# Two attention phases of one block each, with work moved from the head of the phase into its first steps

## The chip, the cores and the metric

One core of a Trainium2 chip. The metric is device time in microseconds (us), the median of several executions, of the whole program: two attention layers and two expert layers in one launch.

## The reference

The input x is [4, 1024, 256] with a context of [4, 77, 192], all float32. Four layers follow one another, each added to its input after a layer norm:

```python
x = x + xattn(layernorm(x), ctx, Wq, Wk, Wv, Wo, bo)     # 8 heads of 64
x = x + ffn0(layernorm(x))       # each batch goes to 2 of 8 experts, F = 1024, gelu
x = x + xattn(layernorm(x), ctx, Wq1, Wk1, Wv1, Wo1, bo1) # 16 heads of 64
x = x + ffn1(layernorm(x))       # 16 experts each choose 64 tokens per batch
```

with `q = x Wq`, `k = ctx Wk`, `v = ctx Wv`, a softmax over the 77 context rows of `q k^T / 8` for each head, and `out = (softmax v) Wo + bo`. Only the two attention layers are touched.

## The kernel before, in words

`attention_phase` (line 103) runs once for each attention layer: `a0` with 8 heads and `load` set (it also loads everything and projects K and V), `a1` with 16 heads. Engines run their own instruction streams and meet by counting semaphores. A `Block` ends in a barrier of all engines.

The work is cut into passes (a batch and a group of 8 heads: 4 in `a0`, 8 in `a1`) of 8 tiles of 128 rows: 32 and 64 units. Wq and K are multiplied together beforehand into G' (`g_hi`, `g_lo`, L240), and V and Wo into V' (`v_hi`, `v_lo`, L247), with K and V placed by ACT in block-diagonal tiles (`kdiag`, `vdiag`; `place_k`, L273, and `place_v`, L279). Each float32 factor is an upper half, rounded by ACT, and a lower half, the rest, made by DVE; three products of halves make one product.

A step s does, on PE: `prep` (transposes of a normalised tile, L445), `scores` (L467), one `setup` piece for the next pass (four G' pieces, then three V' pieces of 6, 8 and 2 matrix instructions in the trace), `probs_transpose` of unit s-2 (L477) and `attend` of unit s-3 (L487). ACT makes upper halves, copies transposed probabilities (L526) and takes the exponential (L520). DVE takes maxima (L568), subtracts, sums, and makes lower halves. POOL scales probabilities and makes their lower halves. `prep` and `setup` share one PSUM bank, `misc_bank`. Each use has a number, and PE waits before it until all uses with a lower number are free:

```python
if bank is misc_bank:
    pe.wait_ge(misc_free, n)
```

Ahead of the steps stands a block of its own (L320 to L437). In it `a0` loads its inputs, PE makes the 8 projections of K and V of its own layer (L349), then the 16 of the next layer between the 7 `setup` pieces of pass 0, ACT copies and places them, DVE takes the statistics of batches 0 and 1, and POOL zeroes `kdiag` and `vdiag`. After its barrier a second block starts with the preps of units 0 and 1, then the steps. Batches 2 and 3 have their statistics taken in steps 0 to 7, two a step, and their means in steps 8 and 9.

Of the kernel before, what the change touches and what calls it, by code (L numbers as in the profile page):

```python
# [102 lines left out]
def attention_phase(pr, name, heads, kT, vT, bo_in, load=None):  # L103
# [29 lines left out]
    with ExitStack() as ctx:  # L133
# [45 lines left out]
        diag_zeroed, power_set, pad_zeroed = sem("diag_zeroed"), sem("power_set"), sem("pad_zeroed")  # L179
# [12 lines left out]
        BARE, LATE = (0, 2) if load else (B - 1, B - 1)  # L192
# [18 lines left out]
        FIRST_BANK = [pr.bank[j] for j in (4, 5, 6, 7, 0, 1, 4, 3, 2)]  # L211
        FIRST_USES = [("setup", 0, j) for j in range(SETUP)] + [("prep", u) for u in range(AHEAD)]
        uses, at = [], len(FIRST_USES)
        for s in range(UNITS):
            now = {}
            if prep_due(s + AHEAD):
                now["prep"] = (at, ("prep", s + AHEAD))
                at += 1
            if s % NT < SETUP and s // NT + 1 < PASSES:
                now["setup"] = (at, ("setup", s // NT + 1, s % NT))  # L220
                at += 1
            uses.append((now, at))

        def used_before(s):
            return uses[s - 1][1] if s else len(FIRST_USES)

# [3 lines left out]

        def first_preps():
            return [(n, use) for n, use in enumerate(FIRST_USES) if use[0] == "prep"]
# [49 lines left out]
        OWN = 2 * pairs  # L282
        NEXT = HEADS[1] if load else 0

        def next_of_setup(j):
            if j < 0:
                return range(0, NEXT // 2)
            return range(NEXT // 2 + j * NEXT // 2 // SETUP, NEXT // 2 + (j + 1) * NEXT // 2 // SETUP)

# [5 lines left out]
        def take_mean(dve, b):  # L295
            dve.wait_ge(bare_stats_done, ((b + 1 if b < LATE else B) - BARE) * NT)
# [23 lines left out]
        with nc.Block() as block:  # L320
            @block.sync
            def _(sp):
                if load:
                    x_in, ident, ctxT_in, wk_in, wv_in, wqT_in, wo_in = load

                    def halves(w):
                        return w.rearrange("(c p) n -> p c n", p=CH)

                    def batch(b):
                        return pr.x[:, bass.ts(b, NT), :], x_in[b].rearrange("(t p) d -> p t d", p=P), batch_in[b]  # L330

                    for dst, src, done in ((cT[:], halves(ctxT_in), proj_in), (wk, halves(wk_in[0]), proj_in),
                                           (wv, halves(wv_in[0]), proj_in), (w_next[:, 0], halves(wk_in[1]), next_in[0]),
                                           batch(0),
                                           (wqT, wqT_in.rearrange("(c p) n -> p c n", p=P), pr.weights_in[0]),
                                           (wo, wo_in.rearrange("(c p) n -> p c n", p=P), pr.weights_in[0]),
                                           (pr.ident[:], ident, ident_in), batch(1),
                                           (w_next[:, 1], halves(wv_in[1]), next_in[1]), batch(2), batch(3)):
                        sp.dma_start(dst, src).then_inc(done, 16)
                sp.dma_start(bo[:], bo_in.to_broadcast([P, D])).then_inc(bo_read, 16)  # L340
                if load:
                    sp.wait_ge(ident_in, 16)
                sp.wait_ge(bo_read, 16)

            @block.tensor
            def _(pe):
                def project(dst, w, j):
                    for c in range(2):
                        mm = pe.matmul(dst[:, 0:B * NC], w[:, c, bass.ts(j, P)], cT[:, c, :], start=(c == 0), stop=(c == 1))  # L349
                    mm.then_inc(proj_done, 1)  # L350

                def project_next(j):
                    for m in next_of_setup(j):
                        half, mm = divmod(m, NEXT // 2)
                        if mm == 0:
                            pe.wait_ge(next_in[half], 16)
                        pe.wait_ge(proj_copied, OWN + m - 1)
                        project(pr.bank[2 + m % 2], w_next[:, half], mm)

                if load:  # L360
                    pe.wait_ge(proj_in, 48)
                    for j in range(OWN):
                        if j >= 4:
                            pe.wait_ge(proj_copied, j - 3)
                        project(pr.bank[j % 4], wk if j < pairs else wv, j % pairs)
                    project_next(-1)

                pe.wait_ge(pr.weights_in[layer], 32)
                for j in range(SETUP):
                    if j == 0:  # L370
                        pe.wait_ge(kdiag_ready, 2)
                    if j == 2 * KD:
                        pe.wait_ge(vdiag_ready, 2)
                    if j == SETUP - 1:
                        pe.wait_ge(misc_free, 1)
                    setup(pe, FIRST_BANK[j], 0, j).then_inc(misc_written, 1)
                    project_next(j)

            @block.scalar
            def _(act):  # L380
                def project_copy(n, m, bank):
                    act.wait_ge(proj_done, m + 1 + (OWN if n else 0))
                    kv, j = divmod(m, HEADS[n] // 2)
                    dst = (pr.vT if kv else pr.kT)[n][:, j, :]
                    act.activation(dst, bank[:, 0:B * NC], ACT.Copy).then_inc(proj_copied, 1)

                if load:
                    for j in range(OWN):
                        project_copy(0, j, pr.bank[j % 4])
                    act.wait_ge(proj_copied, OWN)  # L390
                act.wait_ge(diag_zeroed, 1)
                for odd in range(2):
                    place_k(act, 0, odd)
                act.wait_ge(diag_zeroed, 2)
                for odd in range(2):
                    place_v(act, 0, odd)
                for odd in range(2):
                    place_k(act, 1, odd)
                if load:
                    for m in next_of_setup(-1):  # L400
                        project_copy(1, m, pr.bank[2 + m % 2])
                for j in range(SETUP):
                    act.wait_ge(misc_written, j + 1)
                    setup_hi(act, FIRST_BANK[j], 0, j).then_inc(misc_hi, 1)
                    for m in next_of_setup(j):
                        project_copy(1, m, pr.bank[2 + m % 2])
                for odd in range(2):
                    place_v(act, 1, odd)
                for u in range(AHEAD):
                    normalise(act, u)  # L410

            @block.vector
            def _(dve):
                dve.memset(ex[:, :, GW:PW], 0.0).then_inc(pad_zeroed, 1)
                if load:
                    for b in range(BARE, LATE):
                        for t in range(NT):
                            take_stats(dve, b, t)
                        take_mean(dve, b)
                else:  # L420
                    dve.scalar_tensor_tensor(out=pr.shift[:, 0:BARE * NT], in0=pr.mean[:, 0:BARE * NT], scalar=-1.0,
                                             in1=pr.rstd[:, 0:BARE * NT], op0=ALU.mult,
                                             op1=ALU.mult).then_inc(shift_done, BARE)
                for j in range(SETUP):
                    dve.wait_ge(misc_hi, j + 1)
                    setup_lo(dve, FIRST_BANK[j], 0, j).then_inc(misc_free, 1)

            @block.gpsimd
            def _(pool):
                pool.memset(kdiag[:], 0.0).then_inc(diag_zeroed, 1)  # L430
                pool.memset(vdiag[:], 0.0).then_inc(diag_zeroed, 1)
                pool.memset(power[:], -0.5).then_inc(power_set, 1)
                pool.wait_ge(power_set, 1)
                if load:
                    pool.memset(pr.one[:], 1.0)
                    for b in range(BARE, LATE):
                        take_rstd(pool, b)  # L437

        block = ctx.enter_context(nc.Block())

        @block.tensor
        def _(pe):
            def prep(bank, u):
                for kd in range(KD):
# [1419 lines left out]
```

## Time and profile before

| | us |
|---|---|
| three runs | 1155.73, 1158.95, 1155.79 |
| median | 1155.79 |
| profiled execution | 1153.68 |
| its span, first to last instruction | 1151.8 |

| engine | busy us | share |
|---|---|---|
| PE (TensorE matmul) | 1010.7 | 88% |
| PEld (weight load) | 928.0 | 81% |
| DVE (VectorE) | 759.6 | 66% |
| ACT (ScalarE) | 546.0 | 47% |
| POOL (GpSimd) | 532.0 | 46% |

The first attention phase has its last PE work at about 218 us, the second begins at about 622. Shares are means over stages with different limits, so the stages have to be looked at one by one. Matrix instructions are pipelined and their ends are modelled; weight loads show better when PE moved on. Float32 products appear as two matrix instructions each.

### The profile page before, as it was taken

The page shows a single profiled execution, that of the slowest core. Times are in us where ns is not written, and L with a number is a line of the kernel's source. Part 1 is how long each engine was busy: PE and PEld are TensorE (multiplying, and loading weights), DVE is VectorE, ACT ScalarE, POOL GpSimd, SP SyncE. Part 2 cuts the span into 40 slices and gives each one's busy share as a digit, 9 for nine tenths or more (in the row PEclk, how much of TensorE's full clock was granted, in tenths as well). Part 3 has the DMA queues.
Part 4 walks back from the last instruction along what each step waited for, and adds up shares of the span by engine and source line. Part 5 has one row for each costly group of instructions (what it writes and reads, how often), then busy time and mean ns, then how long its engine had stood idle before and what let it go on. Part 6 is the DMA issues. An engine that isn't in the chain of part 4 may idle for free. (4 is left out here: it accounts for less than half of the span.)

```text
span 1151.8 us, 19216 instructions
## 1 busy us (share of the span) xinstructions
PE 1010.7 (88%) x6860; PEld 928.0 (81%) x6860; DVE 759.6 (66%) x1721; ACT 546.0 (47%) x1140; POOL 532.0 (46%) x526
## 2 busy tenths in 40 slices
PE   6899999659999999999997799999999997258772
PEld 4688999438899999999997799999999993057772
DVE  2289888585667666676643687778778764748661
ACT  3466766244333243343323556667557543147551
POOL 2068768782010010010001476766667760259896
PEclk9899999879999999999999899999999998669886
DMA  9000000040220220201200000000000007347754
GB/s 279 1 1 2 1 1 1 2 146 1 74 74 1 74 74 1 73 30 44 73 1 5 1 1 1 1 1 1 1 1 1 1 1 241 109 149 199 165 114 50
DMA packets 49441, 57.61 MB, mean 50 GB/s; under 512 B 5000, under 2 KB 45520, under 8 KB 49360
## 3 DMA queue, kind: packets, MB, share of 16 engines
q1 hardware_dynamic: 43216, 48.15, 13.2%
q0 software_dynamic: 6144, 8.39, 4.4%
q8 instruction: 50, 0.82, 0.3%
q14 instruction: 31, 0.25, 0.1%
HBM read 43.95 MB, written 12.58 MB: 49 GB/s over the span
## 5 line engine op out<-in xcount | busy, mean ns | idle before, releaser
L1017 ACT ACTIVATE f0.hid<-banks,f0.b 128x512 f32<-128x512 f32 x128 | 88.3, 690 | 230.0 <-PE banks L894 224.8
L86 POOL TENSOR_TENSOR wait_carry<-one 128x1 f32<-128x1 f32 x97 | 40.1, 425 | 296.9 <-DVE f0.xn L1083 148.5
L911 PE MATMUL banks<-f0.w_hi,f0.h_hi 128*128 128x256 f32 x512 | 146.1, 285 | 0.0
L911 PE MATMUL banks<-f0.w_hi,f0.h_lo 128*128 128x256 f32 x512 | 142.9, 279 | 0.0
L911 PE MATMUL banks<-f0.w_lo,f0.h_hi 128*128 128x256 f32 x512 | 142.8, 279 | 0.0
L664 POOL TENSOR_TENSOR a1.pT_lo<-a1.pT,a1.pT_hi 128x640 fp32r<-128x640 f32 x64 | 100.7, 1573 | 84.0 <-ACT a1.pT L527 84.0
L1102 DVE CAST f0.h_hi<-f0.hid 128x512 fp32r<-128x512 f32 x128 | 56.0, 437 | 123.5 <-ACT f0.hid L1017 123.2
L894 PE MATMUL banks<-f0.xT_hi,f0.w_hi 128*128 128x512 f32 x256 | 101.1, 395 | 8.7 <-DVE f0.w_lo L1096 8.7
L894 PE MATMUL banks<-f0.xT_hi,f0.w_lo 128*128 128x512 f32 x256 | 101.3, 396 | 0.0
L894 PE MATMUL banks<-f0.xT_lo,f0.w_hi 128*128 128x512 f32 x256 | 101.0, 395 | 0.0
L911 PEld LDWEIGHTS banks<-f0.w_hi,f0.h_hi 128*128 128x128 f32 x512 | 96.2, 188 | 5.4 <-issue 1.1
L911 PEld LDWEIGHTS banks<-f0.w_hi,f0.h_lo 128*128 128x128 f32 x512 | 96.6, 189 | 3.8
L487 PE MATMUL banks<-a1.v_hi,a1.pT_hi 128*128 128x256 f32 x320 | 95.7, 299 | 1.9 <-POOL a1.pT_lo L664 1.9
L911 PEld LDWEIGHTS banks<-f0.w_lo,f0.h_hi 128*128 128x128 f32 x512 | 96.9, 189 | 0.0
L1104 DVE TENSOR_TENSOR f0.h_lo<-f0.hid,f0.h_hi 128x512 fp32r<-128x512 f32 x128 | 90.2, 705 | 4.4
L487 PE MATMUL banks<-a1.v_lo,a1.pT_hi 128*128 128x256 f32 x320 | 90.5, 283 | 0.0
L487 PE MATMUL banks<-a1.v_hi,a1.pT_lo 128*128 128x256 f32 x320 | 90.4, 282 | 0.0
L659 POOL TENSOR_TENSOR a1.ex<-a1.ex,a1.rc 128x616 f32<-128x616 f32 x64 | 78.0, 1219 | 22.0 <-DVE a1.rc L585 19.4
L467 PE MATMUL banks<-a1.g_hi,a1.xT_hi 128*128 128x308 f32 x256 | 81.4, 318 | 0.0
L467 PE MATMUL banks<-a1.g_hi,a1.xT_lo 128*128 128x308 f32 x256 | 78.3, 306 | 0.0
L467 PE MATMUL banks<-a1.g_lo,a1.xT_hi 128*128 128x308 f32 x256 | 78.0, 305 | 0.0
L664 POOL TENSOR_TENSOR a0.pT_lo<-a0.pT,a0.pT_hi 128x640 fp32r<-128x640 f32 x32 | 50.2, 1570 | 30.5 <-ACT a0.pT L527 30.4
(253 smaller groups left out, 3161.8 us busy)
## 6 DMA issues: line engine op xcount, KB each, us to landing
stage<-f_w SPq DMA_DIRECT2D x16, 1024.0 KB, 6.3
f1.raw<-f_w SPq DMA_DIRECT2D x48, 256.0 KB, 3.7
x_res<-x_in SPq DMA_DIRECT2D x4, 1024.0 KB, 11.6
xn_rows<-f1c.xn SPq DMA_DIRECT2D x4, 1024.0 KB, 5.6
out<-x_res SPq DMA_DIRECT2D x4, 1024.0 KB, 10.6
stage<-a_wqT SPq DMA_DIRECT2D x1, 1024.0 KB, 7.1
stage<-a_wo SPq DMA_DIRECT2D x1, 1024.0 KB, 9.4
a0.w_next<-a_wk SPq DMA_DIRECT2D x1, 768.0 KB, 8.6
```

The source lines that it names most:

```text
L86: ins = engine.tensor_tensor(spare, self.one[:], self.one[:], ALU.mult)
L467: mm = pe.matmul(score_bank[u % 2][:, half, :], xt[:, kd, bass.ts(t, P)], gm[:, p, kd, bass.ts(half, HALF)], start=(i == 0), stop=(i == 3 ...
L487: mm = pe.matmul(av_bank[:, 0:D], pt[:, u % 2, bass.ts(c, P)], vm[:, p, c, :], start=(i == 0), stop=(i == 3 * NCH - 1))
L659: pool.tensor_tensor(e3, e3, rc[:, u % 2, :].unsqueeze(2).to_broadcast([P, GH, NC]), ALU.mult).then_inc(mul_done, 1)
L664: pool.tensor_tensor(pT_lo[:, u % 2, :], pT[:, u % 2, :], pT_hi[:, u % 2, :].bitcast(F32), ALU.subtract).then_inc(pT_lo_done, 1)
L894: mm = pe.matmul(h_bank[i % 2][:], w1_of(wt, j, kd, f), xt[:, kd, bass.ts(c, CHK)], start=(n == 0), stop=(n == 3 * KD - 1))
L911: mm = pe.matmul(y_of(i, t), ht[:, i % RING, bass.ts(t, P)], w2_of(wt, j, f), start=(f == 0 and n == 0 and t % 2 == 0), stop=(f == FT - 1 ...
L1017: act.activation(hid[:, i % 2, :], h_bank[i % 2][:], ACT.Gelu, bias=b1[:, j, f:f + 1]).then_inc(gelu_done, 1)
L1102: dve.tensor_copy(h_hi[:, i % RING, :], hid[:, i % 2, :]).then_inc(h_hi_done, 1)
L1104: dve.tensor_tensor(h_lo[:, i % RING, :], hid[:, i % 2, :], h_hi[:, i % RING, :].bitcast(F32), ALU.subtract).then_inc(h_lo_done, 1)
```

## The change

- The two blocks of a phase become one; the barrier between them goes.
- `FIRST` now holds the four G' pieces of pass 0 and two preps. The three V' pieces of pass 0 are made after the scores of steps 0, 1 and 2, in banks 4, 5 and 6.
- In `a0` the 16 projections of the next layer are made one a step in steps 4 to 19, after the `setup` piece, in `misc_bank`; ACT's copy frees the bank.
- DVE zeroes `kdiag` in place of POOL; ACT normalises units 0 and 1 around the placements.
- Statistics of batch 1 move to steps 0 and 1, four a step, of batch 2 to steps 3 to 6, of batch 3 to steps 8 to 11.
- The order of loads changes.

```diff
-        BARE, LATE = (0, 2) if load else (B - 1, B - 1)
+        BARE, LATE = (0, 1) if load else (B - 1, B - 1)
+        STATS_AT = {1: (0, 4), 2: (3, 2), 3: (8, 2)} if load else {B - 1: (0, 1)}
...
-        FIRST_USES = [("setup", 0, j) for j in range(SETUP)] + [("prep", u) for u in range(AHEAD)]
+        NEXT = HEADS[1] if load else 0
+        NEXT_AT = 4
+        FIRST = ([(j, ("setup", 0, j), pr.bank[4 + j]) for j in range(2 * KD)]
+                 + [(2 * KD + u, ("prep", u), pr.bank[2 + u]) for u in range(AHEAD)])
...
             if prep_due(s + AHEAD):
-                now["prep"] = (at, ("prep", s + AHEAD))
+                first.append((at, ("prep", s + AHEAD), misc_bank))
+                at += 1
+            if s < len(V_USES):
+                later.append((at, ("setup", 0, 2 * KD + s), pr.bank[4 + s]))
                 at += 1
             if s % NT < SETUP and s // NT + 1 < PASSES:
-                now["setup"] = (at, ("setup", s // NT + 1, s % NT))
+                later.append((at, ("setup", s // NT + 1, s % NT), misc_bank))
                 at += 1
+            if NEXT_AT <= s < NEXT_AT + NEXT:
+                later.append((at, ("next", s - NEXT_AT), misc_bank))
+                at += 1
...
-        with nc.Block() as block:
...
-                        batch(0), wqT, wo, ident, batch(1), w_next V, batch(2), batch(3)   (after ctxT, wk, wv, w_next K)
+                        wqT, batch(0), ident, wo, batch(1), w_next K, batch(2), w_next V, batch(3)   (after ctxT, wk, wv)
...
             def misc(n, use, bank):                                  # PE
...
                 if bank is misc_bank:
-                    pe.wait_ge(misc_free, n)
+                    reach(pe, misc_free, n if n >= len(FIRST) else 0)
+                elif use[0] == "setup" and use[2] >= 2 * KD:
+                    pe.wait_ge(misc_free, use[2] - 2 * KD + 1)
...
+                elif use[0] == "next":
+                    half, m = divmod(use[1], NEXT // 2)
+                    mm = project(bank, w_next[:, half], m)
...
                     scores(s)
-                    if "setup" in uses[s][0]:
-                        misc(*uses[s][0]["setup"])
+                    for n, use, bank in after[s]:
+                        misc(n, use, bank)
...
         @block.scalar
...
                 act.wait_ge(misc_written, n + 1)
+                if use[0] == "next":
+                    half, m = divmod(use[1], NEXT // 2)
+                    act.activation((pr.vT if half else pr.kT)[1][:, m, :], bank[:, 0:B * NC],
+                                   ACT.Copy).then_inc(misc_free, 1)
+                    return
...
+                    if q == 0 and t == len(V_USES) - 1:
+                        for odd in range(2):
+                            place_v(act, 1, odd)
...
                     score_max(s)
-                    if "setup" in uses[s][0]:
-                        misc(*uses[s][0]["setup"])
-                    score_sub(s)
+                    if s < len(V_USES):
+                        score_sub(s)
+                    for n, use, bank in after[s]:
+                        misc(n, use, bank)
+                    if s >= len(V_USES):
+                        score_sub(s)
```

In the last part, DVE's, `after[s]` holds the `setup` pieces; it skips the uses named "next".

## Rows read from the trace of the kernel before

**Rows 1.** Windows: stretch, length, busy us (count) per engine, PE clock, DMA share, GB/s.
```profile
0.00:50.69 50.69, 37.20 (x135) 27.04 (x135) 12.05 (x48) 21.12 (x46) 10.01 (x15) 0.94 0.56 159
...
71.70:153.82 82.12, 79.66 (x609) 78.04 (x608) 70.44 (x172) 55.63 (x134) 61.01 (x54) 1.00 0.01 1
...
622.00:637.24 15.24, 8.61 (x39) 7.54 (x39) 4.37 (x11) 9.26 (x21) 5.99 (x6) 0.81 0.04 10
```

**Rows 2.** Timeline, head of the first phase: start, us, engine, line, operation [idle before].
```profile
19.63 0.94 ACT L273 ACTIVATE a0.kdiag<-kT 64x308 f32<-64x308 f32 x2
...
20.56 2.71 DVE L293 BATCH_NORM_STATS2 a0.bare_stats<-x_res 128x6 f32<-128x256 f32 x8 [3.31 <-DMA x_res<-x_in]
...
45.11 0.43 ACT L385 ACTIVATE vT<-banks 128x308 f32<-128x308 f32 x1 [0.61 <-PE banks L349]
...
48.63 0.38 ACT L512 ACTIVATE a0.xT_hi<-banks 128x256 fp32r<-128x256 f32 x1 [1.00 <-PE banks L445]
...
50.69 0.61 PE L467 MATMUL banks<-a0.g_hi,a0.xT_hi 128*128 128x308 f32 x1
```

**Rows 3.** Timeline, a step with a G' piece (step 11).
```profile
109.13 0.59 PEld L240 LDWEIGHTS banks<-a0.kdiag,stage 128*128 128x128 f32 x4
...
109.66 0.60 PEld L477 LDWEIGHTS banks<-ident,a0.ex 128*128 128x128 f32 x5
...
109.99 0.43 ACT L254 ACTIVATE a0.g_hi<-banks 128x308 fp32r<-128x308 f32 x1 [1.35 <-PE banks L240]
110.45 0.48 DVE L262 SCALAR_TENSOR_TENSOR a0.g_lo<-banks,a0.g_hi 128x308 fp32r<-128x308 f32 x1 [0.18 <-ACT a0.g_hi L254]
```

**Rows 4.** Timeline, the three V' pieces (steps 12, 13, 14), load and lower half.
```profile
113.91 1.19 PEld L247 LDWEIGHTS banks<-stage,a0.vdiag 128*128 128x128 f32 x6
...
116.17 0.69 DVE L267 TENSOR_TENSOR a0.v_lo<-banks,a0.v_hi 128x512 fp32r<-128x512 f32 x1 [1.13 <-ACT a0.v_hi L257]
...
119.47 1.62 PEld L247 LDWEIGHTS banks<-stage,a0.vdiag 128*128 128x128 f32 x8
...
122.16 0.69 DVE L267 TENSOR_TENSOR a0.v_lo<-banks,a0.v_hi 128x512 fp32r<-128x512 f32 x1 [1.50 <-ACT a0.v_hi L257]
...
125.44 0.33 PEld L247 LDWEIGHTS banks<-stage,a0.vdiag 128*128 128x128 f32 x2
...
126.63 0.42 DVE L267 TENSOR_TENSOR a0.v_lo<-banks,a0.v_hi 128x256 fp32r<-128x256 f32 x1
```

**Rows 5.** Timeline, score maxima of steps 4 and 20 of the first phase.
```profile
71.70 0.80 DVE L568 TENSOR_REDUCE a0.mx<-banks 128x8 f32<-128x616 f32 x1
...
153.82 0.80 DVE L568 TENSOR_REDUCE a0.mx<-banks 128x8 f32<-128x616 f32 x1
```

**Rows 6.** Timeline, head of the second phase.
```profile
622.16 1.12 POOL L430 MEMSET a1.kdiag<- 128x1232 f32 x1 [54.91 <-POOLq L719]
...
622.25 0.14 DVE L414 MEMSET a1.ex<- 128x96 f32 x1 [0.38 <-PEq L719]
...
623.31 0.94 ACT L273 ACTIVATE a1.kdiag<-kT 64x308 f32<-64x308 f32 x2 [6.66 <-POOL a1.kdiag L430]
624.40 4.00 PE L240 MATMUL banks<-a1.kdiag,stage 128*128 128x154 f32 x16 [4.23 <-ACT a1.kdiag L273]
...
637.24 0.61 PE L467 MATMUL banks<-a1.g_hi,a1.xT_hi 128*128 128x308 f32 x1
```

**Rows 7.** Timeline (first line) and windows (others, columns as in rows 1): clock.
```profile
23.02 8.18 PE L349 MATMUL banks<-a0.ctxT,a0.w_next 96*128 96x308 f32 x24 [1.81 <-ACT kT L385]
...
24.00:26.00 2.00, 2.00 (x6) 1.30 (x5) 0.29 (x3) 0.43 (x1) 1.63 (x1) 0.50 1.10 349
...
58.00:60.00 2.00, 1.02 (x6) 0.56 (x5) 1.97 (x5) 0.63 (x2) 0.81 (x1) 1.00 0.00 0
```

More of the change, by code:

```diff
@@ L178, in attention_phase @@
         bo_read = sem("bo_in")
-        diag_zeroed, power_set, pad_zeroed = sem("diag_zeroed"), sem("power_set"), sem("pad_zeroed")
+        kdiag_zeroed, vdiag_zeroed = sem("kdiag_zeroed"), sem("vdiag_zeroed")
         misc_written, misc_hi, misc_free = sem("misc_written"), sem("misc_hi"), sem("misc_free")
@@ L188, in attention_phase, with stats_of_step, means_of_step @@
         bare_rstd_done, shift_done = sem("bare_rstd_done"), sem("shift_done")
-        BARE, LATE = (0, 2) if load else (B - 1, B - 1)
+        BARE, LATE = (0, 1) if load else (B - 1, B - 1)
+        STATS_AT = {1: (0, 4), 2: (3, 2), 3: (8, 2)} if load else {B - 1: (0, 1)}
+        def stats_of_step(s):
+            return [(b, t) for b, (lo, n) in STATS_AT.items() for t in range(NT) if lo + t // n == s]
+        def means_of_step(s):
+            return [b for b, (lo, n) in STATS_AT.items() if lo + NT // n == s]
         bare_stats = sb("bare_stats", [P, B, NT, 6])
@@ L207, in attention_phase, with halved_before @@
         assert SETUP < NT
-        FIRST_BANK = [pr.bank[j] for j in (4, 5, 6, 7, 0, 1, 4, 3, 2)]
-        FIRST_USES = [("setup", 0, j) for j in range(SETUP)] + [("prep", u) for u in range(AHEAD)]
-        uses, at = [], len(FIRST_USES)
+        OWN = 2 * pairs
+        NEXT = HEADS[1] if load else 0
+        NEXT_AT = 4
+        FIRST = ([(j, ("setup", 0, j), pr.bank[4 + j]) for j in range(2 * KD)]
+                 + [(2 * KD + u, ("prep", u), pr.bank[2 + u]) for u in range(AHEAD)])
+        before, after, used = [], [], []
+        at = len(FIRST)
         for s in range(UNITS):
-            now = {}
+            first, later = [], []
             if prep_due(s + AHEAD):
-                now["prep"] = (at, ("prep", s + AHEAD))
+                first.append((at, ("prep", s + AHEAD), misc_bank))
+                at += 1
+            if s < len(V_USES):
+                later.append((at, ("setup", 0, 2 * KD + s), pr.bank[4 + s]))
                 at += 1
             if s % NT < SETUP and s // NT + 1 < PASSES:
-                now["setup"] = (at, ("setup", s // NT + 1, s % NT))
+                later.append((at, ("setup", s // NT + 1, s % NT), misc_bank))
                 at += 1
-            uses.append((now, at))
+            if NEXT_AT <= s < NEXT_AT + NEXT:
+                later.append((at, ("next", s - NEXT_AT), misc_bank))
+                at += 1
+            before.append(first)
+            after.append(later)
+            used.append(at)
         def used_before(s):
-            return uses[s - 1][1] if s else len(FIRST_USES)
+            return used[s - 1] if s else len(FIRST)
+        def halved_before(n):
+            return sum(use[0] != "next" for step in [FIRST] + before + after for m, use, _ in step if m < n)
         def vdiag_rows(lo, off):
@@ L229, in vdiag_rows @@
             return v[:, :, off:off + NC]
-        def first_preps():
-            return [(n, use) for n, use in enumerate(FIRST_USES) if use[0] == "prep"]
         def setup(pe, bank, q, j):
@@ L280, in place_v @@
                            ACT.Copy).then_inc(vdiag_ready, 1)
[L282 to L288, printed above, removed]
         def take_stats(dve, b, t):
@@ L295, in take_mean @@
         def take_mean(dve, b):
-            dve.wait_ge(bare_stats_done, ((b + 1 if b < LATE else B) - BARE) * NT)
+            dve.wait_ge(bare_stats_done, (b + 1 - BARE) * NT)
             for t in range(NT):
@@ L318, in normalise @@
                            bias=pr.shift[:, i:i + 1]).then_inc(xn_ready, 1)
-        with nc.Block() as block:
[L321 to L437, printed above, removed]
@@ L439, in attention_phase, with _, halves, batch @@
-        block = ctx.enter_context(nc.Block())
+        block = ctx.enter_context(nc.Block())
+        @block.sync
+        def _(sp):
+            if load:
+                x_in, ident, ctxT_in, wk_in, wv_in, wqT_in, wo_in = load
+                def halves(w):
+                    return w.rearrange("(c p) n -> p c n", p=CH)
+                def batch(b):
+                    return pr.x[:, bass.ts(b, NT), :], x_in[b].rearrange("(t p) d -> p t d", p=P), batch_in[b]
+                for dst, src, done in ((cT[:], halves(ctxT_in), proj_in), (wk, halves(wk_in[0]), proj_in),
+                                       (wv, halves(wv_in[0]), proj_in),
+                                       (wqT, wqT_in.rearrange("(c p) n -> p c n", p=P), pr.weights_in[0]),
+                                       batch(0), (pr.ident[:], ident, ident_in),
+                                       (wo, wo_in.rearrange("(c p) n -> p c n", p=P), pr.weights_in[0]),
+                                       batch(1), (w_next[:, 0], halves(wk_in[1]), next_in[0]), batch(2),
+                                       (w_next[:, 1], halves(wv_in[1]), next_in[1]), batch(3)):
+                    sp.dma_start(dst, src).then_inc(done, 16)
+            sp.dma_start(bo[:], bo_in.to_broadcast([P, D])).then_inc(bo_read, 16)
+            sp.wait_ge(bo_read, 16)
@@ L441, in _, with project @@
         @block.tensor
         def _(pe):
+            def project(dst, w, j):
+                for c in range(2):
+                    mm = pe.matmul(dst[:, 0:B * NC], w[:, c, bass.ts(j, P)], cT[:, c, :], start=(c == 0), stop=(c == 1))
+                return mm
             def prep(bank, u):
@@ L446, in prep, with misc @@
                 return mm
-            def misc(n, use, bank=misc_bank):
+            def misc(n, use, bank):
                 if use[0] == "prep":
+                    if load and use[1] == 0:
+                        pe.wait_ge(ident_in, 16)
                     pe.wait_ge(xn_ready, preps_before(use[1]) + 1)
+                elif use[0] == "next":
+                    if use[1] % (NEXT // 2) == 0:
+                        pe.wait_ge(next_in[use[1] // (NEXT // 2)], 16)
                 elif use[2] == 0:
@@ L455, in misc @@
                 if bank is misc_bank:
-                    pe.wait_ge(misc_free, n)
-                (prep(bank, use[1]) if use[0] == "prep" else setup(pe, bank, use[1], use[2])).then_inc(misc_written, 1)
+                    reach(pe, misc_free, n if n >= len(FIRST) else 0)
+                elif use[0] == "setup" and use[2] >= 2 * KD:
+                    pe.wait_ge(misc_free, use[2] - 2 * KD + 1)
+                if use[0] == "prep":
+                    mm = prep(bank, use[1])
+                elif use[0] == "next":
+                    half, m = divmod(use[1], NEXT // 2)
+                    mm = project(bank, w_next[:, half], m)
+                else:
+                    mm = setup(pe, bank, use[1], use[2])
+                mm.then_inc(misc_written, 1)
             def scores(u):
@@ L473, in probs_transpose @@
                 pe.wait_ge(mul_done, u + 1)
+                if u == 0:
+                    pe.wait_ge(misc_free, used[1])
                 reach(pe, pT_copied, u)
@@ L490, in attend @@
                 mm.then_inc(av_done, 1)
-            for n, use in first_preps():
-                misc(n, use, FIRST_BANK[n])
+            if load:
+                pe.wait_ge(proj_in, 48)
+                for j in range(OWN):
+                    reach(pe, proj_copied, j - 3)
+                    project(pr.bank[j % 4], wk if j < pairs else wv, j % pairs).then_inc(proj_done, 1)
+            pe.wait_ge(pr.weights_in[layer], 32)
+            for n, use, bank in FIRST:
+                if load and use == ("prep", 0):
+                    pe.wait_ge(proj_copied, OWN)
+                misc(n, use, bank)
             for s in range(STEPS):
                 if s < UNITS:
-                    if "prep" in uses[s][0]:
-                        misc(*uses[s][0]["prep"])
+                    for n, use, bank in before[s]:
+                        misc(n, use, bank)
                     scores(s)
-                    if "setup" in uses[s][0]:
-                        misc(*uses[s][0]["setup"])
+                    for n, use, bank in after[s]:
+                        misc(n, use, bank)
                 if LAG_T <= s < UNITS + LAG_T:
@@ L507, in _, with misc @@
         def _(act):
-            def misc(n, use, bank=misc_bank):
+            def misc(n, use, bank):
                 act.wait_ge(misc_written, n + 1)
+                if use[0] == "next":
[3 more added lines that the diff above has]
+                    return
                 if use[0] == "prep":
@@ L528, in probT_copy @@
                 ins.then_inc(pT_copied, 1)
-            for n, use in first_preps():
-                misc(n, use, FIRST_BANK[n])
-                normalise(act, use[1] + 2)
+            if load:
+                for j in range(OWN):
+                    act.wait_ge(proj_done, j + 1)
+                    kv, m = divmod(j, pairs)
+                    act.activation((pr.vT if kv else pr.kT)[0][:, m, :], pr.bank[j % 4][:, 0:B * NC],
+                                   ACT.Copy).then_inc(proj_copied, 1)
+                act.wait_ge(proj_copied, OWN)
+            else:
+                normalise(act, 0)
+            act.wait_ge(kdiag_zeroed, 1)
+            for odd in range(2):
+                place_k(act, 0, odd)
+            if load:
+                normalise(act, 0)
+            normalise(act, 1)
+            act.wait_ge(vdiag_zeroed, 1)
+            for odd in range(2):
+                place_v(act, 0, odd)
+            for n, use, bank in FIRST:
+                misc(n, use, bank)
+                if use[0] == "prep":
+                    normalise(act, use[1] + 2)
+            for odd in range(2):
+                place_k(act, 1, odd)
             for s in range(UNITS + LAG_T):
@@ L535, in _ @@
                 if s < UNITS:
-                    if "prep" in uses[s][0]:
-                        misc(*uses[s][0]["prep"])
+                    for n, use, bank in before[s]:
+                        misc(n, use, bank)
                     if prep_due(s + AHEAD + 2):
@@ L541, in _ @@
                         place_v(act, q + 1, t)
-                    if "setup" in uses[s][0]:
-                        misc(*uses[s][0]["setup"])
+                    for n, use, bank in after[s]:
+                        misc(n, use, bank)
+                    if q == 0 and t == len(V_USES) - 1:
+                        for odd in range(2):
+                            place_v(act, 1, odd)
                     if t in (NT - 2, NT - 1) and q + 2 < PASSES:
@@ L552, in _, with misc @@
         def _(dve):
-            def misc(n, use, bank=misc_bank):
-                dve.wait_ge(misc_hi, n + 1)
+            def misc(n, use, bank):
+                if use[0] == "next":
+                    return
+                dve.wait_ge(misc_hi, halved_before(n) + 1)
                 if use[0] == "prep":
@@ L617, in batch_mean @@
                 dve.tensor_scalar(ve[:, p, :], mv[:, p, :, 1], EPS, None, ALU.add).then_inc(ve_done, 1)
-            for n, use in first_preps():
-                misc(n, use, FIRST_BANK[n])
+            dve.memset(ex[:, :, GW:PW], 0.0)
+            if not load:
+                dve.scalar_tensor_tensor(out=pr.shift[:, 0:BARE * NT], in0=pr.mean[:, 0:BARE * NT], scalar=-1.0,
+                                         in1=pr.rstd[:, 0:BARE * NT], op0=ALU.mult, op1=ALU.mult).then_inc(shift_done, BARE)
+            dve.memset(kdiag[:], 0.0).then_inc(kdiag_zeroed, 1)
+            for b in range(BARE, LATE):
+                for t in range(NT):
+                    take_stats(dve, b, t)
+                take_mean(dve, b)
+            for n, use, bank in FIRST:
+                misc(n, use, bank)
             for s in range(STEPS):
@@ L635, in _ @@
                     residual(s - LAG_RES)
-                if s < UNITS and "prep" in uses[s][0]:
-                    misc(*uses[s][0]["prep"])
+                if s < UNITS:
+                    for n, use, bank in before[s]:
+                        misc(n, use, bank)
                 if 1 <= s <= UNITS:
@@ L642, in _ @@
                     score_max(s)
-                    if "setup" in uses[s][0]:
-                        misc(*uses[s][0]["setup"])
-                    score_sub(s)
+                    if s < len(V_USES):
+                        score_sub(s)
+                    for n, use, bank in after[s]:
+                        misc(n, use, bank)
+                    if s >= len(V_USES):
+                        score_sub(s)
                 if load and 0 <= s - ROUTER_AT < NT:
                     router_sum(s - ROUTER_AT)
-                for b in range(LATE, B):
-                    if s < NT:
-                        take_stats(dve, b, s)
-                    if s == NT + b - LATE:
-                        take_mean(dve, b)
+                for b in means_of_step(s):
+                    take_mean(dve, b)
+                for b, t in stats_of_step(s):
+                    take_stats(dve, b, t)
         @block.gpsimd
@@ L676, in rstd @@
                 pool.tensor_tensor(pr.rstd[:, bass.ts(b, NT)], ve[:, p, :], power[:], ALU.pow).then_inc(rstd_done, 1)
+            pool.memset(power[:], -0.5)
+            if load:
+                pool.memset(pr.one[:], 1.0)
+            pool.memset(vdiag[:], 0.0).then_inc(vdiag_zeroed, 1)
+            pool.wait_ge(vdiag_zeroed, 1)
+            for b in range(BARE, LATE):
+                take_rstd(pool, b)
+            pool.wait_ge(bo_read, 16)
             for u in range(AHEAD):
@@ L686, in _ @@
                     add_bo(s + AHEAD)
-                for b in range(LATE, B):
-                    if s == NT + b - LATE:
-                        take_rstd(pool, b)
+                for b in means_of_step(s):
+                    take_rstd(pool, b)
                 if finishes(s - LAG_FIN) and (s - LAG_FIN) % NT == NT - 1:
```

## The prediction

> **What bounds the kernel now.** I read the chain of waits first: it ends in the last phase (expert choice), which the change does not touch. Every phase ends in a barrier of all engines, so a microsecond gained or lost in an attention phase is carried to the end unchanged, and I only need the two attention phases. The windows view by stage comes next. The reader is to see three kinds of time in the first attention phase [rows 1]. Up to 50.69 us, where the first scores start, TensorE (PE) is busy for 37.20 us, but with work that stands ahead of every tile. From the maximum of step 4 (71.70) to that of step 20 (153.82) [rows 5] PE is busy 79.66 of 82.12 us: PE sets the pace and only 2.5 us are idle. The second attention phase has a head of 15.24 us with PE busy for 8.61. Last I read the timeline for the order of instructions inside a step, since what is new there is a wait and not an operation.
>
> **The two heads (removed).** In the old head PE makes the layer's own 8 projections, the 16 of the next layer, G', V', and then passes a barrier. The new head has its own 8 projections, the four G' pieces and two preps. ACT places K' until 19.63 + 0.94 = 20.57 [rows 2]. I let the four pieces run as in the other phase, 4.00 us for 16 instructions [rows 6], so they end at 24.6. The last upper half takes 0.43 [rows 3]: 25.0. From the first prep's upper half to the first scores it took 50.69 - 48.63 = 2.06 [rows 2]: 27.1. Gain 23.6. If the clock is at its full level in those pieces they take about half, and the gain is 25.6; if the two normalisations and V' placements that ACT now does in between push the halves back, some 2 us of it go. I take 23.6, because PE has just idled there, as before the row of 4.00.
>
> In the second phase K' is placed until 623.31 + 0.94 = 624.25, G' runs 4.00 from 624.40, then 0.43 and 2.06: 630.9 where scores began at 637.24 [rows 6]. K' now waits for a zeroing that moved from POOL to DVE, behind two short operations: between 0.14 us (DVE's 96 columns) and POOL's 1.12 for this size, plus the two [rows 6]. I take 0.3 us later than before: gain 6.0.
>
> **Steps 0 to 2 (added, both phases).** V' for pass 0 is now made after the scores of steps 0, 1 and 2. Its banks are its own, but the G' piece of the same step uses the shared bank, and `misc` waits there for all uses before it, the lower half of V' among them. The next step's prep and scores queue on PE behind that G' piece. So a step grows by the whole path from V's first weight load to the end of its lower half: 116.17 + 0.69 - 113.91 = 2.95, 122.16 + 0.69 - 119.47 = 3.38, and 126.63 + 0.42 - 125.44 = 1.61 for the short third one [rows 4]. Step 2 also gets two placements on ACT (0.94, as in [rows 2]) ahead of its copies and its exp, for which the following step's prep waits. Sum 8.9 per phase. It cannot be under PE's own share, 1.19 + 1.62 + 0.33 = 3.1 [rows 4]. It can be more: batch 1's statistics, 2.71 us of DVE [rows 2], now sit in steps 0 and 1 and I cost them at nothing, because DVE has that time while PE makes V'; without this cover they come on top, 11.6. The value is 8.9, which is the rows themselves.
>
> **Steps 4 to 19 of the first phase (moved in).** One projection a step, 16 in all. A projection costs PE 1.04 us (ACT's copies of it come 0.61 + 0.43 apart, waiting for PE only) [rows 2]: 16.6 us. The old head had the same 16, so this alone is no loss; at most 2.5 us fall into PE's idle time [rows 1].
>
> The added wait is dearer. In 14 of these steps (all but 7 and 15) a G' or V' piece of the next pass stands right ahead of the projection, in the same bank. Today PE goes on from the piece to the transposes and the attend product and meets the bank again only in the next step. Now the next instruction on PE is the projection, which waits until ACT has made the upper half and DVE the lower one, and behind it in PE's queue stand the transposes and the attend product, for which ACT, POOL and the residual wait. Nothing can pass it. For a G' piece PE would have gone on at 109.66 and the lower half ends at 110.45 + 0.48 = 110.93: 1.27 us [rows 3]. For V' it is 116.86 - (113.91 + 1.19) = 1.76 and 122.85 - (119.47 + 1.62) = 1.76, for the short one 127.05 - 125.77 = 1.28 [rows 4]. Eight G' steps, four long and two short V' steps: 8 x 1.27 + 4 x 1.76 + 2 x 1.28 = 19.8 us. DVE cannot make this shorter: in a longer step it only has more room. In steps 7 and 15 the projection waits for a prep's lower half, which is long done.
>
> Steps 4 to 19 together: 16.6 + 19.8 - 2.5 = +33.9.
>
> **The rest.** The loads are put in another order in one queue of the same bytes. The projection weights of the next layer move behind the first batches of x and are wanted only at step 4; the first batch now has 512 KB of query weights ahead of it in place of 768 KB. Cost nothing; the cover is ACT's projections, which the normalisation now waits behind. Batch 2 and 3 statistics spread over more steps, in which DVE has more room than before: nothing.
>
> **Sum.** First phase: -23.6 + 8.9 + 33.9 = +19.2. Second: -6.0 + 8.9 = +2.9. Together +22.1. The profiled execution took 1153.68 us (span 1151.8), so 1175.8 by its time; the median of the three runs shown is 2.1 above it: 1178.
>
> Low end of this case: heads 25.6 and 8.0, early steps at 3.1 each: 33.9 + 6.2 - 33.6 = +6.5, 1162. High end: heads 21.6 and 4.0, early steps 11.6 and 8.9, no idle PE time to fall into: 36.4 + 20.5 - 25.6 = +31, 1187.
>
> **Rivals.**
> The waits are covered (the other side). Place: PE in front of the projections and in front of G' in steps 0 to 2. If ACT and DVE are through with the halves when PE comes there, the 19.8 go, and so do 1.76 + 1.76 + 1.28 = 4.8 in each phase, 29.4 together: 22.1 - 29.4 = -7.3, which is 1148.5 by the median. It decides the sign once three quarters of the wait (22.1 of 29.4) are hidden. For it: ACT and DVE are both under 90% busy in these steps [rows 1]. Against it: a piece takes 0.53 us of PE and its halves end 1.80 after its start [rows 3], and no PE work stands between piece and projection. If a fair part but not all is hidden, the time comes out within 0.3% (1157).
>
> TensorE's clock falls in the new gaps. After an idle time of 1.81 us at 23.02 the granted clock was 0.50, the 1.2 GHz level, in the two microseconds from 24 [rows 7]. The new gaps before V' are 1.76. Against it: with PE busy for 1.02 of 2.00 us at 58 the clock stayed at 1.00 [rows 7], and the new steps are fuller than that. A step holds 79.66 / 16 = 5.0 us of PE work, which doubles at the lower level; with the four long V' steps hit that is +20: 1198. The Trainium skill ("TensorE: Matmul & The Clock Gate", section on depth-cycling through PSUM banks) says that a kernel that passes through PSUM banks with short TensorE pauses between its groups had its clock go back and forth. By that rule this rival is the likely case; the trace agrees with it at 24 and not at 58.
>
> **How the numbers follow.** Forecast as above 0.74; clock falls 0.12; waits covered 0.09; partly covered 0.05. Within 0.3% is about what a measurement of this kernel can tell from no change. So slower 0.86, same 0.05, faster 0.09. The forecast's own range, 1162 to 1187, holds about 7 in 10 (a tail of 0.04 lies outside); I widen it upward to part of the clock case and a little downward: 1160 to 1193.
>
> **What would show it.** In the changed profile the first scores stand near 27 us and near 631 less the start's own shift; from the score maximum of step 4 to that of step 20 it takes 82.1 + 33.9 = 116 us; PE waits in front of the projection's matmuls on the lower halves of G' and V', about 1.3 and 1.8 us at a time; and the first phase's last maximum is some 19 us later than at present. If the projections start with no idle time ahead of them, the forecast is wrong in its main term; if the maxima of steps 1 to 3 stay 4.2 us apart, it is wrong in the early steps; if the granted clock leaves 1.00 between step 4 and 19, the second rival holds.

## The result, and the profile after

The changed kernel takes 1175.44 us (median of 4 runs, 1174.3 to 1179.04) against 1157.03 of the kernel before on the same chip: ratio 1.017, 95% interval 1.0149 to 1.0192. It is slower by 1.7%, and the interval lies clear of 1. Forecast were 1178, range 1160 to 1193.

The profiled execution has a span of 1172.5 us in place of 1151.8. The score maxima (DVE's row of the line `score_max`, one a step) cut both phases into terms; a step's stretch runs from its maximum to the next:

| stretch | before | after | measured | forecast |
|---|---|---|---|---|
| to the first maximum, first phase | 54.15 | 27.72 | -26.4 | -23.6 |
| steps 0 to 3, first phase | 17.55 | 26.62 | +9.1 | +8.9 |
| steps 4 to 19 | 82.12 | 115.61 | +33.5 | +33.9 |
| step 20 to the last maximum | 49.78 | 49.79 | 0.0 | 0 |
| to the first maximum of the second phase | 437.10 | 430.64 | -6.5 | -6.0 |
| steps 0 to 3, second phase | 17.75 | 27.07 | +9.3 | +8.9 |
| step 4 to the last maximum | 280.37 | 280.37 | 0.0 | 0 |
| the rest (nearly all of it the last expert phase) | 212.98 | 214.68 | +1.7 | 0 |
| sum | | | +20.7 | +22.1 |

The forecast of the heads was to the first scores and not to the first maximum. To the first scores the first head gained 26.2 us (50.69 to 24.49). The second gained 5.25: 15.08 us from the phase's first instruction (622.16) before, 9.83 (638.55 to 648.38) after. The rest of its 6.5 lies in the scores of step 0 (1.46 us less, while the phase ahead took 0.3 more). They ran at a granted clock of 0.50 before:

```profile
637.24:640.70 3.46, 3.46 (x15) 3.46 (x14) 0.42 (x1) 0.87 (x2) 0.00 (x0) 0.50 0.00 0
```

and of 1.00 after (columns of both as in [rows 1]):

```profile
648.38:650.38 2.00, 2.00 (x15) 1.99 (x15) 0.42 (x1) 1.52 (x4) 0.00 (x0) 1.00 0.03 8
```

The windows of the changed kernel, for the stretches of [rows 1] (columns as there); the edges are the first weight load of the scores, the maxima of steps 4 and 20, and the head of the second phase up to its first scores:

```profile
0.00:24.46 24.46, 13.34 (x53) 9.86 (x54) 7.29 (x27) 10.80 (x24) 4.89 (x9) 1.00 0.99 284
54.34:169.95 115.61, 99.51 (x673) 89.59 (x672) 70.52 (x178) 62.41 (x150) 61.63 (x55) 1.00 0.00 1
638.27:648.35 10.08, 5.09 (x21) 4.88 (x22) 3.93 (x9) 6.53 (x15) 4.92 (x5) 0.66 0.04 14
```

The reader is to see the middle one: DVE and POOL do what they did before in 82.12 us, PE has 64 matrix instructions more, and 16.1 us of PE idle time stand where there were 2.5. The granted clock is 1.00 throughout.

The timeline of one step with a G' piece (step 11), which answers to [rows 3]:

```profile
105.58 0.43 ACT L277 ACTIVATE a0.g_hi<-banks 128x308 fp32r<-128x308 f32 x1 [1.34 <-PE banks L263]
106.04 0.48 DVE L285 SCALAR_TENSOR_TENSOR a0.g_lo<-banks,a0.g_hi 128x308 fp32r<-128x308 f32 x1 [0.18 <-ACT a0.g_hi L277]
106.57 0.82 PEld L363 LDWEIGHTS banks<-a0.ctxT,a0.w_next 96*128 96x128 f32 x4 [1.26 <-DVE a0.g_lo L285]
...
107.46 0.73 PEld L416 LDWEIGHTS banks<-ident,a0.ex 128*128 128x128 f32 x5
```

PE's next weight load waits 1.26 us on the lower half (1.27 was forecast), then the projection is made, and only then start the transposes that followed the G' piece at once before. With a V' piece (step 12) it is 1.88: 1.76, as forecast, to the end of the lower half (114.78) and 0.11 from there to the load. The profile names no releaser for this load, and DVE's lower half for the matrix instruction behind it:

```profile
111.83 1.19 PEld L270 LDWEIGHTS banks<-stage,a0.vdiag 128*128 128x128 f32 x6
...
114.09 0.69 DVE L290 TENSOR_TENSOR a0.v_lo<-banks,a0.v_hi 128x512 fp32r<-128x512 f32 x1 [1.12 <-ACT a0.v_hi L280]
114.89 0.19 PEld L363 LDWEIGHTS banks<-a0.ctxT,a0.w_next 96*128 96x128 f32 x1 [1.88 <-issue]
114.92 0.50 PE L363 MATMUL banks<-a0.ctxT,a0.w_next 96*128 96x308 f32 x1 [1.50 <-DVE a0.v_lo L290]
```

The score maxima of the first five steps, after, are 7.3, 7.2, 7.8 and 4.3 us apart; before they were 4.87, 4.18, 4.19 and 4.31:

```profile
27.72 0.80 DVE L546 TENSOR_REDUCE a0.mx<-banks 128x8 f32<-128x616 f32 x1 [1.81 <-PE banks L404]
35.02 0.75 DVE L546 TENSOR_REDUCE a0.mx<-banks 128x8 f32<-128x616 f32 x1
42.21 0.75 DVE L546 TENSOR_REDUCE a0.mx<-banks 128x8 f32<-128x616 f32 x1
50.03 0.75 DVE L546 TENSOR_REDUCE a0.mx<-banks 128x8 f32<-128x616 f32 x1
54.34 0.80 DVE L546 TENSOR_REDUCE a0.mx<-banks 128x8 f32<-128x616 f32 x1
```

### The profile page after: what moved, and what is told of

It reads as the page before. It is cut to its first block and busy times, and to the rows that moved or that the text cites. A ratio compares the mean times of both kernels' runs of the same rounds, so it can differ in the third digit from the quotient of the medians.

```text
span 1172.5 us, 19200 instructions
## 1 busy us (share of the span) xinstructions
PE 1006.6 (86%) x6860; PEld 921.1 (79%) x6860; DVE 759.7 (65%) x1723; ACT 546.2 (47%) x1140; POOL 532.1 (45%) x524
## 5 line engine op out<-in xcount | busy, mean ns | idle before, releaser
L86 POOL TENSOR_TENSOR wait_carry<-one 128x1 f32<-128x1 f32 x97 | 45.3, 480 | 297.2 <-DVE f0.xn L1080 149.1
L571 DVE TENSOR_TENSOR x_res<-x_res,banks 128x256 f32<-128x256 f32 x96 | 40.3, 420 | 68.1 <-PE banks L426 67.9
```

What stands on the lines that cost most here:

```text
L86: ins = engine.tensor_tensor(spare, self.one[:], self.one[:], ALU.mult)
L571: dve.tensor_tensor(xt, xt, av_bank[:, 0:D], ALU.add).then_inc(res_done, 1)
```

## The experiments

The theory (W): PE waits in order for halves that ACT and DVE make in a bank it shares with the next piece. Rivals: the projections cost their own work wherever they stand (P), and the first steps are long because of statistics and placements (S). The device times of one kernel scatter by several us; the stretch from the last maximum to the end, nearly all of it the last phase, which no kernel here edits, took 210.7 to 219.5 us in these profiles. So the stretches between score maxima carry the verdicts, one profile each, and a device time that goes against them is said. "Steps 4 to 20" is from maximum to maximum.

**Projections later (late).**

```diff
-        NEXT_AT = 4
+        NEXT_AT = 16
```

> The projections of the next layer stand in steps 16 to 31 in place of 4 to 19; steps 23 to 31 have no setup piece. Theory W (PE waits in front of a projection for the halves of the piece before it): the waits of steps 16 to 22 stay, 4 x 1.27 + 2 x 1.76 + 1.28 = 9.9 of 19.8 us, and at most 2.5 us of idle PE time in steps 9 and 10 is no longer filled: 1175.4 - 9.9 + 0 to 2.5 = 1165.5 to 1168, and in the trace steps 24 to 31 take 4.25 + 1.04 = 5.3 us each with no idle time before the projection. Rival P (the projections cost their own work and push the other engines' work aside, wherever they stand): no change beyond 0.3%, 1172 to 1179.

Step 4 to the last maximum took 157.4 us in place of 165.4: -8.0, with 5.28 to 5.30 us a step from 23 to 28, and PE waits in front of the projections of steps 16 to 22 alone. By W -7.4 to -9.9. The device time goes against this: 1172.56 (ratio to before 1.0155, 1.0098 to 1.0211) lies in the range of P and above that of W. The profiled execution, 1166.02, lies in W's; the other four took 1172.46 to 1176.59, and without a trace of them it stays open where they lost the time.

**Projections inside attend (in_attend).**

```diff
             def attend(u, inner):
...
                 for c in range(NCH):
+                    if c == 3:
+                        for n, use, bank in inner:
+                            misc(n, use, bank)
```

ACT's copy of them stands after `exp(s)`.

> The projections stay in steps 4 to 19 and in the same bank, but PE issues each after the ninth of the fifteen products of that step's attend, 1.65 us after the setup piece ends, and ACT copies it out after the exponential. Theory W: the lower half is done by then (1.27 us after a G' piece, 1.76 after a V' piece), the remaining six products cover the copy, and 19 of the 19.8 us of waiting go: 1156 (1154 to 1159), with steps 8 to 11 at about 5.8 us in place of 7.1. Rival P: the same work stands in the same steps, so no more than 2 us: 1173 to 1176.

Steps 4 to 20 took 98.36 us in place of 115.61: -17.25, with steps 8 to 11 at 5.5, 5.9, 5.9, 5.9. 1159.71 us, ratio to before 1.0037 (1.001 to 1.0064), is just above the range of W and far below that of P. The window from maximum to maximum:

```profile
56.05:154.41 98.36, 98.18 (x673) 90.82 (x672) 73.70 (x177) 63.20 (x150) 61.81 (x55) 1.00 0.01 1
```

PE's idle time is gone, with the same work in the same steps and the same bank. P is out as the whole cause. The edit moves ACT's copy as well as PE's product; what each of the two gave was not separated.

**V' first (v_first).**

```diff
-        FIRST = ([(j, ("setup", 0, j), pr.bank[4 + j]) for j in range(2 * KD)]
+        FIRST = [(j, ("setup", 0, j), FIRST_BANK[j]) for j in range(SETUP)]
...
-            if s < len(V_USES):
-                later.append((at, ("setup", 0, 2 * KD + s), pr.bank[4 + s]))
-                at += 1
```

> The three V' pieces of pass 0 go back ahead of the first preps, in both phases; all else as changed. Theory W: the first four periods of the score maxima fall from 26.6 us to about 17.6 in each phase (9 us each), and the heads grow by V's own work, 3.1 us, and up to 2 us of halves: 1175.4 - 18 + 6 to 10 = 1163 to 1167. Rival S (steps 0 to 2 are long because of the statistics of batch 1, the placements in step 2 and the table load of the exponential): the first steps stay within 2 us of 26.6, and with the longer heads the time is 1177 to 1185.

The first four periods fell to 18.4 and 18.1 us (-8.3 and -9.0), the first maximum came 3.3 us later, that of the second phase 2.8 later after the first phase's end. 1163.83 us against 1175.4: late V' costs some 11 us. (The edit also puts DVE's subtraction of steps 0 to 2 back behind the halves.) The maxima of the first phase:

```profile
31.00 0.80 DVE L544 TENSOR_REDUCE a0.mx<-banks 128x8 f32<-128x616 f32 x1 [0.58 <-PE banks L402]
...
39.99 0.75 DVE L544 TENSOR_REDUCE a0.mx<-banks 128x8 f32<-128x616 f32 x1
45.05 0.75 DVE L544 TENSOR_REDUCE a0.mx<-banks 128x8 f32<-128x616 f32 x1
49.36 0.80 DVE L544 TENSOR_REDUCE a0.mx<-banks 128x8 f32<-128x616 f32 x1
```

The third period, 5.06, is still longer than the 4.19 of before. Step 2 keeps the two placements on ACT (0.94 in [rows 2]), and the 0.87 more fits them; it is the one part of S that is left, and it was not tried by itself.

**Half a projection (half).**

```diff
-                for c in range(2):
+                for c in range(parts):
```

`parts` is 1 for the next layer's weights and 2 for the layer's own.

> The projections of the next layer are made with one of their two matrix products, so half of that sum is left out. Theory W: 16 x 0.52 = 8.3 us of PE work go and the waits stay at 1.27 and 1.76: 1167, and the idle time in front of the projections is the same 1.26 us as before. Rival P (what stands behind the projection is pushed aside in proportion to its length): the whole 33.5 us that steps 4 to 19 gained shrink by half: 1158 to 1160.

Steps 4 to 20 took 107.32 us: -8.29, forecast -8.3; one run, 1166.94. The waits are those of the changed kernel. The waits in front of the projection's line in steps 4 to 19 (us, times; each of the 14 is counted once for the weight load and once for the matrix instruction) show these two lines in both traces:

```profile
  DVE a0.g_lo L285: 18.7, 16
  DVE a0.v_lo L290: 14.0, 10
```

With the two loads that show no releaser (3.7 us together) that is 20.3 us of weight loads and 16.1 of matrix instructions. The 16.1 are all of PE's idle time between the maxima of steps 4 and 20. The wait did not change with the length of what waits.

**Statistics back in the head (stats_head).**

```diff
-        BARE, LATE = (0, 1) if load else (B - 1, B - 1)
-        STATS_AT = {1: (0, 4), 2: (3, 2), 3: (8, 2)} if load else {B - 1: (0, 1)}
+        BARE, LATE = (0, 2) if load else (B - 1, B - 1)
+        STATS_AT = {2: (3, 2), 3: (8, 2)} if load else {B - 1: (0, 1)}
```

> The statistics of batch 1 go back to the head; all else as changed. Theory W: they stood beside PE's V' work, so the first four periods of the score maxima stay within 0.5 us of 26.6 (or 28.5 if the clock falls in step 0, as it did in two of the runs so far) and the head does not grow. Rival S (DVE is late in steps 0 and 1): these periods shrink by 1.5 us or more.

The periods were 9.02, 7.18, 7.88 and 4.27, and the first maximum stood at 27.67. The 9.02 is the clock: its mean in that step was 0.72, and the two kernels with statistics and the same clock there took 9.00 and 9.09. At a clock of 1.00 step 1 took 7.18 with them (late) and 7.18 without. So the statistics cost nothing there.

**Projections back in the head (in_head).**

```diff
                     project(pr.bank[j % 4], wk if j < pairs else wv, j % pairs).then_inc(proj_done, 1)
+                for m in range(NEXT):
+                    reach(pe, proj_copied, OWN + m - 3)
+                    kv, j = divmod(m, NEXT // 2)
...
+                    project(pr.bank[m % 4], w_next[:, kv], j).then_inc(proj_done, 1)
```

> Undoes one part: the 16 projections go back to the head, behind the layer's own 8 and ahead of G'; one block and late V' stay. Theory W: steps 4 to 20 fall from 115.6 to 79.6 to 82.1 us, the head grows by 16.6 us of projections and some wait for the weights: 1175.4 - 34.8 + 17 = 1157 to 1161. Rival P (the loss in steps 4 to 20 is only the projections' own work, moved): head and steps cancel, 1172 to 1178.

Steps 4 to 20 took 82.15 us, as before; the first maximum came at 45.08, 17.4 later. 1160.2 us, ratio to before 1.0019 (0.9992 to 1.0045). So the 33.5 us split into 98.36 - 82.15 = 16.2 of projections, for which the head pays 17.4 when it has them, and 17.25 of waiting.

**Both undone (in_head_v_first).** The edits of the last and of V' first.

> Undoes both moves and keeps the single block, the order of loads, the zeroing on DVE and the spread statistics. Theory W: these parts are what the change gains: 1158.5 - 11.2 = 1147 (1145 to 1150), 8 to 10 us under the kernel before, most of it at the two heads where a barrier and the normalisation stood. Rival (the barrier cost next to nothing; the heads gained only what was moved out of them): 1155 to 1158.

1147.1 us, ratio 0.9926 (0.9894 to 0.9958). The single block, the order of loads, the zeroing on DVE and the spread statistics are together a gain of 0.7%: the first maximum stands at 51.60 in place of 54.15 and the second phase's comes 432.75 in place of 437.10 after the first phase's last. What each of them gives was not tried.

**Both repaired (in_attend_v_first).**

> Both repairs together: the projections issued inside attend, and the V' pieces of pass 0 ahead of the first preps. Theory W: the two savings are in different steps and add up. Steps 4 to 20 take 98.4 us as with the first repair alone, the first four periods 18.4 and 18.1 as with the second, the heads as with the second: 1175.4 - 17.2 - 11.2 = 1147, below the kernel before by 0.8%. Rival (the time saved in one place is waited for in the other, or the clock falls again in the first steps): 1152 to 1157.

1144.53 us (1140.67 to 1147.16), ratio to before 0.9894 (0.9861 to 0.9927): steps 4 to 20 at 98.35, first periods 18.36 and 18.11. The savings add up, and this version beats the kernel before and the changed one. Against the one above it pays 16.1 more in steps 4 to 20 and has the first maximum 20.2 earlier; by device time the two are not told apart.

## Why the prediction was right

- **The wait in front of the projections**: 19.8 us forecast; 17.25 went when the wait was taken away. The prediction counted from the end of the piece's weight load, and by the loads the 14 waits are 20.3. The piece's matrix instructions run on behind their loads (by the profile's modelled ends), and PE itself was idle for 16.1. So the mechanism held and its size was 2.6 too high. It is the step on which the sign hung: the rival of covered waits is out.
- **The projections' own work**: 16.6 less 2.5 of idle time. Half of each projection took 8.29 away, so the whole is 16.6 as forecast. But in steps 4 to 20 the projections cost 16.2 where PE no longer waits (98.36 - 82.15), although PE's idle time fell from 2.5 to 0.2 us there: PE's busy time grew by 18.5 and not by 16.6. Why was not tried. This term is 2.1 too low and the wait 2.6 too high; that +33.9 met +33.5 so closely is luck.
- **V' in steps 0 to 2**: 8.9 a phase forecast, 9.1 and 9.3 measured. With a granted clock of 1.00 in all these steps (in_head against in_head_v_first), late V' costs 26.28 - 18.34 = 7.9 and 26.17 - 18.08 = 8.1; the rows of the prediction without the placements add up to 7.9. The 9.3 holds some 0.9 us of a lower clock that the prediction did not have in these steps (step 1 of the second phase: 7.29 us at 0.85, and 6.40 at 1.00 in in_head). The statistics cost nothing, as said.
- **The head of the first phase** was under-sized: first scores at 24.49 in place of 27.1. Of these 2.6 us, 1.4 are chance as far as the runs show. K' was placed by 19.18 in place of the 20.57 taken over from [rows 2], since the first 32 matrix instructions took 10.43 us and not 11.67: PE went from 5 to some 10 instructions in 2 us at about 11 us, before at about 14, both at a granted clock of 1.00. In the ten profiles this change of pace came between 11.1 and 13.8 us, and with the new order of loads K' was placed between 18.93 and 20.81; why was not tried. The other 1.2: the four G' pieces took 2.34 us at a clock of 1.00 in place of the 4.00 of [rows 6], less 0.15 before the first piece and 0.3 because ACT, without a pause, came to their upper halves at 21.16 only, behind the normalisations and placements.

```profile
7.31 10.43 PE L363 MATMUL banks<-a0.ctxT,a0.ex 96*128 96x308 f32 x32 [7.31 <-DMA a0.ex<-a_wv]
...
18.24 0.94 ACT L296 ACTIVATE a0.kdiag<-kT 64x308 f32<-64x308 f32 x2
...
19.33 2.34 PE L263 MATMUL banks<-a0.kdiag,stage 128*128 128x154 f32 x16 [1.59 <-ACT a0.kdiag L296]
...
21.16 1.38 ACT L277 ACTIVATE a0.g_hi<-banks 128x308 fp32r<-128x308 f32 x4
```

  Both are bounds that the prediction gave: the faster pieces came in full, and of ACT's 2 us only 0.3.
- **The head of the second phase** gained 5.25 us to the first scores where 6.0 were forecast: the pieces took 4.45 (at a clock of 0.50), and ACT started to place K' 0.74 us later after the phase's first instruction and not 0.3, since DVE's zeroing took 1.08. That the table has 6.5 is the clock of the first scores, which the prediction left out.
- **The clock** did not fall in steps 4 to 19 in any profile, so the second rival is out there: 14 pauses of 1.3 to 1.9 us in steps of 6.8 to 8.7 left it at 1.00. The rule of the Trainium skill on depth-cycling ("TensorE: Matmul & The Clock Gate") did not decide the time: the trace does not agree with it in steps 4 to 19. What fits it lies in the first steps, which the prediction did not name for it: step 0 of the first phase had a clock of 0.72 in three of the six profiles with late V'.
- **The sum**: by the medians the change costs 18.4 us where 22.1 were forecast. Most of the difference is the first head's 2.8.

## What to carry to other kernels

An engine that executes in order pays a wait once for every piece of work put behind a producer it had been running ahead of (here 14 times, 17.25 us): before work is moved into "free" steps of a shared buffer, count what the previous user of that buffer still needs, and issue the new work after something else that covers it. Work moved from a head into a loop gains next to nothing when the same engine sets the pace of both: the projections cost 16.2 us in the loop, and 17.4 in the head. Work taken out of a head into the first steps of a pipeline can be dear, because a pipeline that is still filling has little to run beside it: V' cost some 3 us in each head and 8 to 9 in the steps.

## What the runs showed of the hardware

With late V' the first steps leave PE idle twice a step (1.50 and 1.12 us in step 0 of the changed kernel), and the granted clock then fell in some executions and not in others. Of the six kernels with late V', step 0 of the first phase took 6.99 us in two (mean clock 1.00), 7.30 in one (0.97) and 9.00 to 9.09 in three (0.72). The first four periods of the second phase took 26.2 in two (1.00), 27.1 in two (0.85 and 0.92 in steps 1 and 2) and 30.3 in two (0.73 and 0.71 in steps 0 and 1). The three kernels with V' first took 18.3 and 18.1, at 1.00 throughout. Windows of the kernel with projections inside attend, in step 0 (the last three columns are the clock, the DMA share and GB/s):

```profile
32.00:34.00 2.00, 0.89 (x4) 0.92 (x5) 1.51 (x5) 1.23 (x3) 0.00 (x0) 0.66 0.00 0
34.00:36.00 2.00, 2.00 (x10) 2.00 (x9) 1.55 (x4) 0.68 (x2) 0.33 (x1) 0.50 0.03 8
```

The level is 0.50, the 1.2 GHz one, behind a stretch in which PE was busy for 0.89 of 2.00 us. In the kernel with later projections the clock stayed at 1.00 in the same step through two such stretches, of 0.81 and then 0.77 us:

```profile
30.00:32.00 2.00, 0.77 (x4) 0.56 (x4) 0.59 (x3) 0.89 (x2) 1.45 (x3) 1.00 0.00 0
```

What sets which execution it hits stays open; none of the runs here tells.
